# The second layer's last feed-forward chunk: gate and up products in whole f32

**Profile.** How to read it: one execution, slowest core, us unless ns; L and a number is a source line. 1 busy time by engine, 2 the same in 40 slices (tenths; PEclk the granted TensorE clock), 3 DMA queues, 4 the chain that set the end, 5 groups by cost and what they waited for, 6 DMA issues and landing times.

```text
span 177.2 us, 2894 instructions; the slowest of 8 cores (173.9 to 177.2 us)
## 1 busy us (share of the span) xinstructions
PE 160.5 (91%) x1017; PEld 139.0 (78%) x1017; DVE 127.0 (72%) x256; ACT 88.7 (50%) x157; POOL 61.5 (35%) x66
## 2 busy tenths in 40 slices
PE   7736999999999999999999999999999999999720
PEld 7634776999999888888888999998799878778620
DVE  0845579785977547357977767287898898999783
ACT  3604456546655743365393435223667975642611
POOL 2027039781344649053652445122221711000001
PEclk9996599999999999999999999999999999999985
DMA  5986895354066401999979552400000252000001
GB/s 164 186 179 212 258 293 160 118 173 108 12 227 191 178 0 12 271 273 288 303 277 204 197 171 84 120 4 0 2 0 0 40 203 59 4 0 0 0 0 59
DMA packets 9518, 22.28 MB, mean 126 GB/s; under 512 B 1568, under 2 KB 1952, under 8 KB 9504
## 3 DMA queue, kind: packets, MB, share of 16 engines
q1 hardware_dynamic: 9360, 22.04, 42.3%
q10 hardware_dynamic: 144, 0.07, 0.2%
HBM read 21.84 MB, written 0.26 MB: 125 GB/s over the span
## 4 chain that ended last, share of the span: by engine, by line
PE 67%; issue 16%; DMA 6%; DVE 4%; ACT 2%; SPq 2%; POOL 1%; POOLq 0%; DVEq 0%
PE ring L1175 13%; PE ring L1172 13%; PE ring L1171 12%; DMA raw_gu<-w_mix_dram 6%; PE acc L1163 5%; PE acc L1164 5%; PE acc L1165 5%; PE acc L1210 3%; PE acc L1182 2%; PE acc L1227 2%; PE acc L1217 1%; DVE stats L761 1%; SPq L388 1%; ACT y L585 1%; PE acc L1175 1%
## 5 line engine op out<-in xcount | busy, mean ns | idle before, releaser
L431 POOL TENSOR_TENSOR wgu_lo<-raw_gu,wgu_hi 128x512 fp32r<-128x512 f32 x18 | 29.3, 1631 | 35.9 <-ACT wgu_hi L535 35.9
L1172 PE MATMUL ring<-xT_hi,wgu_lo 128*128 128x256 f32 (+1 forms) x120 | 35.6, 318 | 0.0
L1171 PE MATMUL ring<-xT_hi,wgu_hi 128*128 128x256 f32 (+1 forms) x120 | 35.6, 318 | 0.0
L425 POOL TENSOR_TENSOR rstd<-var_eps,minus_half 128x1 f32<-128x1 f32 x19 | 10.8, 570 | 55.6 <-DVE var_eps L768 55.5
L1171 PEld LDWEIGHTS ring<-xT_hi,wgu_hi 128*128 128x128 f32 x120 | 22.8, 190 | 2.1 <-ACT xT_hi L529 0.2
L1172 PEld LDWEIGHTS ring<-xT_hi,wgu_lo 128*128 128x128 f32 x120 | 22.8, 190 | 1.9
L535 ACT CAST wgu_hi<-raw_gu 128x1024 fp32r<-128x1024 f32 x21 | 21.8, 1046 | 3.6 <-DMA raw_gu<-ffn_gu_dram 3.6
L1175 PE MATMUL ring<-xT_lo,wgu_hi 128*128 128x256 f32 (+1 forms) x120 | 23.5, 318 | 0.0
L831 DVE TENSOR_TENSOR wgu_lo<-raw_gu,wgu_hi 128x512 fp32r<-128x512 f32 x18 | 16.7, 930 | 9.2 <-ACT wgu_hi L535 9.2
L563 ACT CAST g_hi<-prod 128x256 fp32r<-128x256 f32 (+2 forms) x17 | 8.0, 470 | 30.5 <-DVE prod L914 30.5
L851 DVE TENSOR_TENSOR wd_lo<-raw_d,wd_hi 128x512 fp32r<-128x512 f32 x16 | 21.2, 1329 | 0.6 <-ACT wd_hi L540 0.6
(11 more groups left out here) (206 smaller groups left out, 341.2 us busy)
## 6 DMA issues: line engine op xcount, KB each, us to landing
raw_gu<-ffn_gu_dram SPq DMA_DIRECT2D x22, 512.0 KB, 5.0
raw_d<-ffn_d_dram SPq DMA_DIRECT2D x22, 256.0 KB, 5.4
x<-x_in_dram SPq DMA_DIRECT2D x4, 256.0 KB, 5.7
raw_gu<-mask_dram SPq DMA_DIRECT2D x4, 256.0 KB, 5.3
raw_gu<-w_mix_dram SPq DMA_DIRECT2D x4, 256.0 KB, 10.2
raw_gu<-w_qkv_dram SPq DMA_DIRECT2D x1, 768.0 KB, 5.1
bo<-b_o_dram SPq DMA_DIRECT2D x1, 256.0 KB, 3.8
raw_gu<-w_o_dram SPq DMA_DIRECT2D x1, 256.0 KB, 5.7
```

Of the source, the lines that this page charges most:

```text
L431: G.tensor_tensor(lo[:, 0].rearrange("p k m -> p (k m)"), raw_gu[:, r, 0:KC * P], f32(hi[:, 0].rearrange("p k m -> p (k m)")), ALU.subtrac ...
L1171: nc.tensor.matmul(dst, w[0], m[0], start=start and q == 0, stop=False)
L1172: nc.tensor.matmul(dst, w[late], m[1 - late], start=False, stop=False)
```

**Timings so far.**

| what | before |
|---|---|
| median of 3 runs | 178.9 us |
| the profiled execution: time, and span of its slowest core | 179.4 us, 177.2 us |
| spans of the cores | 173.9 to 177.2 us |
| granted TensorE clock, mean of each core | 0.965 to 0.988 |
| TensorE busy | 160.5 us, 91% |
| VectorE busy | 127.0 us, 72% |
| ScalarE busy | 88.7 us, 50% |
| GpSimd busy | 61.5 us, 35% |

**Computes.**

```python
def _L1_ffn_ref(x, w_gate, w_up, w_down):
    xf = x.astype(jnp.float32) / 128.0
    gate = jnp.einsum('bsh,ih->bsi', xf, w_gate)
    up = jnp.einsum('bsh,ih->bsi', xf, w_up)
    inter = jax.nn.silu(gate) * up
    inter_q = jnp.trunc(jnp.clip(inter * 128.0, -128.0, 127.0)).astype(jnp.int8)
    down = jnp.einsum('bsi,hi->bsh', inter_q.astype(jnp.float32), w_down)
    out = jnp.trunc(jnp.clip(down * 128.0, -128.0, 127.0)).astype(jnp.int8)
    return out
...
x = x + _layernorm(_L1_ffn_ref(_layernorm(x, axis=-1), ...), axis=-1)
```

**Patch.** For chunk 21 alone, gate and up take the loaded f32 weights from `raw_gu` as they are, against a whole f32 copy of the transposed activation (`xT_whole`, in the space of `y[:, 1]`). Four products of 256 columns stand where twelve stood. ScalarE's cast of chunk 21's gate and up weights and the two subtractions behind it are gone; two ScalarE copies of 128x256 from PSUM are new. As `LATE` is one shorter, the split of chunk 21's down weights comes one group earlier on ScalarE and VectorE. TensorE waits for the copies before the first transpose that reuses their PSUM bank.

```diff
-LATE = list(range(NI + NS, NG))
+LATE = list(range(NI + NS, NG - 1))
+WHOLE = NG - 1
...
+        xT_whole = y[:, 1].rearrange("p (k m) -> p k m", k=KC)
...
-            for g in LATE:
+            for g in (*LATE, WHOLE):
                 load_gu(g)
-            for g in LATE:
+            for g in (*LATE, WHOLE):
                 load_d(g)
...
             d_high(NI + 8)
             d_high(NI + 9)
+            for h in range(2):
+                act.wait_ge(xT_lo_ready, T_IN3 + h + 1)
+                S.copy(xT_whole[:, 2 * h:2 * h + 2], last_T(h)).then_inc(xT_whole_ready, 1)
             act.wait_ge(silu1_scale_ready, 1)
...
+            def gate_up1_whole(j):
+
+                r, used = raw_place(WHOLE)
+                w = raw_gu[:, r].rearrange("p (a k m) -> p a k m", a=2, k=KC)
+                pe.wait_ge(gu_loaded[r], 16 * used)
+                pe.wait_ge(prod1_ready, j - 3)
+                for k in range(KC):
+                    ins = nc.tensor.matmul(ring[:, j % 4, 0:2 * P], xT_whole[:, k], w[:, :, k], start=k == 0,
+                                           stop=k == KC - 1)
+                ins.then_inc(gu1_ready, 1)
+
...
             for j in range(NGRP):
-                gate_up1(j)
+                if j < NGRP - 1:
+                    gate_up1(j)
+                else:
+                    gate_up1_whole(j)
+                if j == 2:
+                    pe.wait_ge(xT_whole_ready, 2)
                 if j >= 2:
                     transpose_group(j - 2)
                 if j >= 4:
```

More of the change, by code:

```diff
@@ L245, in build_two_layers @@
             "gu1_ready silu1_done prod1_ready sgn_ready rnd_ready diff_ready over_ready step_ready quant_ready")
-        quant_transposed, quantT_ready, down1_done, u_ready = sems(
-            "quant_transposed quantT_ready down1_done u_ready")
+        quant_transposed, quantT_ready, down1_done, u_ready, xT_whole_ready = sems(
+            "quant_transposed quantT_ready down1_done u_ready xT_whole_ready")
         def f32(ap):
```

**Predicted.** The prediction took VectorE to bound the kernel where the change acts, from 145 to 167.6 us. Only its 1.2 us counted, the rest costing nothing: 178.9 - 1.2 = 177.7 us, with 8 chances in 10 for 176.9 to 178.7 us.

**Outcome.** The edit saved 0.66% of the run time.

| | before | after |
|---|---|---|
| median of the timed runs (20 each, compared on the same chips) | 178.52 us | 177.59 us |
| ratio after to before | | 0.9934, 95% interval 0.9906 to 0.9962 |
| the profiled execution: time, and span of its slowest core | 179.4, 177.2 us | 177.68, 175.8 us |
| VectorE busy, instructions | 127.0 us, 256 | 126.3 us, 254 |
| TensorE busy, matmul records | 160.5 us, 1017 | 161.3 us, 1013 |

What follows compares the result with a forecast made beforehand.

Steps and rivals of the forecast that it cites:

- the spacing of three starts: On VectorE, chunk 21's two subtractions (starts 159.27, 159.87) disappear ahead of group 3's product (160.47), saving 1.20 us.
- The down-weight subtraction moves one group earlier at no cost: On VectorE, the subtraction for the down weights stays, one group earlier; its 0.60 us of spacing is paid either way.
- ScalarE's two new copies are free: ScalarE loses a 1.04 us cast and gains two small copies in 1.77 us where it idled: no cost.
- The four f32 products take about 2 us: On TensorE, if each is worth several passes of 0.12 us, the four take about 2 us, ending near 163.0.
- the prediction's 1.6 us: On TensorE, the twelve 256-column products given up were put at about 1.6 us, from 161.07 to 162.67.
- Up to roughly 3 us of f32 products cost nothing or a few tenths: On TensorE, up to roughly 3 us nearly free: group 5's silu is wanted by 164.2, with 0.52 us idle behind it.
- The strongest way to slower: On TensorE, f32 products of 1.5 us each end at 167.1; group 5's product starts near 167.5; kernel 180.6 us.

**Why the prediction was right, and where one step was wrong.**

The kernel became 0.66% faster, about 1.2 us (ratio 0.9934, interval 0.9906 to 0.9962; medians 178.52 and 177.59 us). The main cause is that VectorE, which runs without a gap from the first group's product to the last group's in the last feed-forward, no longer makes the two low-part subtractions of the last chunk, 0.60 us each. With both subtractions put back and everything else of the change kept, the time from group 0's product to the last residual row went from 22.95 us back to 24.15 us, what it was before (group 0 is the first of the last feed-forward's six groups). With both taken out of the kernel before and its twelve products and its cast kept, that time fell from 24.15 to 22.96 us, and the kernel took 176.79 us against 178.64 us. One thing stays open: with the subtractions put back the whole kernel still took 177.92 us against 178.64 us (ratio 0.9959, interval 0.9924 to 0.9995), and that difference lies outside this stretch.

- VectorE bounds the stretch, and the saving is the spacing of three starts, from the first of the two subtractions to the product behind them, 160.47 - 159.27 = 1.20 us: right. It measured 24.15 - 22.95 = 1.20 us, and within 0.03 us of that on every core. The rows' durations, 0.68 and 0.69 us, would have said 1.37 us; consecutive rows overlap, so the starts are what counts.
- The down-weight subtraction moves one group earlier at no cost: right. It took 0.60 us from 158.97 to 159.57, as it had in its old place.
- ScalarE's two new copies are free: right. Its idle time ahead of the first silu shrank from 1.77 to 1.23 us, and the silu's reader, VectorE, started no later against it.
- The four f32 products take about 2 us: they took 1.73 us from their start to the next instruction's, 0.43 us each. The twelve they replaced take 1.45 us in the same measure when nothing interrupts them; the prediction's 1.6 us counted to the end of the last row. The exchange makes TensorE's part 0.28 us longer, where the prediction had 0.4 us, and TensorE had room for either.
- Up to roughly 3 us of f32 products cost nothing or a few tenths, because group 5's silu waits for them and TensorE idles 0.52 us behind them: this step failed. It named the wrong wait, and it counted as room an idle time that went away when VectorE's rows came earlier. For the silu alone 3 us was sound: with eight f32 products, 3.45 us, group 5's product started 0.53 us late, so the silu allows about 2.9 us. But with six, 2.59 us, the stretch grew by 0.40 us, though the silu was in time and VectorE lost nothing ahead of group 5. With eight it grew by 1.24 us and the kernel was level with the one before (ratio 1.0016, interval 0.9978 to 1.0055). What ends last is TensorE's queue: behind the products stand three groups of down products and the transposes, in fixed order, and the last transpose must be ready when VectorE's last quantized group is. The room there is about 0.47 us beyond the 1.73 us (0.86 us added, 0.40 us felt; 1.72 us added, 1.24 us felt), as the kernel after shows between the starts ahead of its last transpose, 0.48 us. So the room ends near 2.2 us, and from there each microsecond costs nearly a whole one; 3 us would have cost about 0.8 us, an estimate. The forecast time survived because both the 2 us it reckoned with and the 1.73 us measured lie below that edge, which it did not know.
- The strongest way to slower, an f32 product of 1.5 us and a kernel of 180.6 us, didn't happen. From 2.2 us and a gain of 1.20 us, the price that cancels the gain is about 0.85 us a product by estimate, twice the 0.43 us measured. The 180.6 us went by the silu; by TensorE's queue four such products would have cost 6.0 - 2.2 - 1.2 = 2.6 us more than the kernel before, 181.5 us, an estimate that no run tried.

The Trainium skill, FP8 and Floating Point Precision, section TensorE Precision Notes, says that true FP32 takes four passes through the array, for the high and low parts of both operands. The trace agrees in size: 0.43 us for 256 columns against 0.12 us from start to start for a product of one part by one part, 3.6 times. It shows each product as two matmul records and two weight loads of 190 ns, so four passes are not seen as four records.

**What to carry to other kernels.**

Where an engine has no gaps and sets the time, a deleted instruction is worth the distance from its start to the next start, if the engine that takes over its work has room. Look for that room on the whole rest of the second engine's queue, up to the point where both engines meet again, and not only at the first reader of the moved work. Read it in the order of things after the change: idle time that is a wait for the first engine goes away when that one gets faster. On TensorE one whole f32 product here replaces three split ones at 1.2 times their time (1.73 to 1.45 us), so it pays where the engine that makes the parts is the one without gaps and TensorE idles before it next has to be on time. To place a gain below 1% on cores that differ by over 3 us, take two rows of the same core around the change: the ruler was the same within 0.03 us on all eight cores of each of the kernels before and after. Such a ruler does not replace the whole time: here it was back at its old value while the whole time was not.

**What the runs showed of the hardware that was not expected.**

A whole f32 product of 128x128 by 256 columns appears as two matmul records with their own weight loads, spaced 1.73 / 8 = 0.22 us apart, each 1.8 times the 0.12 us spacing of an fp32r product of the same shape. The page of the profile gives both kinds the type f32 in the matmul rows; they are told apart by their operands and by the doubled count (x8 for four instructions).
